# Loads of adj in the second pass made as two of four rows, in opposite order on two queues

## The chip, the cores and the metric

The kernel runs on one core of a Trainium2 chip. The metric is the device time of one execution in microseconds (us); smaller is better. All five engines of the core work side by side: TensorE (PE), VectorE (DVE), ScalarE (ACT), GpSimd (POOL) and SyncE (SP), and 16 DMA engines move data between HBM and the on-chip memory (SBUF, 128 partitions).

## The reference, cut to what matters

`adj` is 8192 x 8192 in float32 (256 MiB), `x` is 8192 x 64. Two layers are computed one behind the other, and each needs all of `adj`:

```python
# layer 0
Ax = A @ x
outer = 0.01 * sum(x * Ax, axis=1, keepdims=True)
x = layernorm(x + 1.0 - 0.1 * x - outer)
# layer 1: node_adj = edge_adj = adj, diagonal taken out
node_support = concat([(A > 0) @ h, (A < 0) @ h], axis=1)
edge_output = gru_cell(node_support, h, ...)
att = softmax over each row of where(A > 0, e_plus, NEG_INF) ...   # e_plus: one number per row
edge_support = (att * A) @ hw
node_output = gru_cell(edge_support, h, ...)
x = layernorm(x + d_edge * edge_output + d_node * node_output)
```

So `adj` has to be read twice, 268 MB each time: layer 1 needs the normalized rows of layer 0. In the second reading the products `A @ h` and `sign(A) @ h` are needed, a row of A being the contraction, which is why A is transposed on the way.

## The kernel before, in words

**First pass (`class First`, to about 700 us).** Strips of `adj` of 128 rows x 2048 columns (1 MB) are loaded by SyncE alone into a ring of 8 slots. Each partition gets one piece of 8 KB.

**Second pass (`class Fast`).** The 8192 rows are taken in K = 16 blocks of 512 rows. A block is loaded in U = 8 units of 2 MB. The ring is the same memory, now seen as SLOTS = 4 slots of 16 KB per partition. A unit `v` covers 256 rows of the block (`rows = v % 2` says which half; RH = 8 groups of Q = 32 rows) and, for each of the four groups of 32 partitions g = 0 to 3, a stretch of UC x Q = 512 columns starting at column 2048 g + 512 (v // 2). `load_unit` (L243) issues one DMA for each g: 32 partitions, each with 8 pieces of 2 KB that lie 32 rows (1 MB) apart in `adj`. It is called with the groups (0, 1) by SyncE and (2, 3) by ScalarE, so each of the two has a DMA queue of its own: q1 is SyncE's, q10 is ScalarE's. All four DMAs of a unit raise one semaphore of its slot by 16 when they end.

**The order of work round a unit.** GpSimd waits until the unit is complete (L778), and sets the diagonal to zero in it (`no_diagonal`, L780). VectorE then transposes it in 32 x 32 blocks (L912, 16 halves in a block, each 2048 elements in a partition); ScalarE takes the sign of each transposed half (L1031) into a second tile; TensorE multiplies both (L1111 the values, L1123 the signs). A slot is free again when VectorE has transposed both of its halves: SyncE waits for that (`turned`, L818) and issues its two loads of the unit four further on. ScalarE issues its two behind the instruction for the sign of halves 2 and 3 of every four (L1036). Small steps for the block before are laid between the halves: on ScalarE the copies of sums, an exponential, the tanh of the gates (L1061, L1063, L1066 ahead of half 11) and of the new state (L1071); on VectorE the steps that use them (L958 waits for L1063). Once a block SyncE issues the store of a finished result behind the loads of unit 4 (L812), on the same queue q1, and GpSimd reloads rows of h by its own queue q0 (L853).

The first four units of block 0 are loaded at the end of the first pass (L376 by SyncE, L566 by ScalarE). A second, complete version of the pass (`class Full`) calls `load_unit` too; it is run only if a check of the signs asks for it, and it is not run here.

Of the kernel before, what the change touches and what calls it, by code (L numbers as in the profile page):

```python
# [6 lines left out]
Q = 32  # L7
G = P // Q
BANK = 512
# [16 lines left out]
def carry(eng, s_carry):  # L26


    eng.sem_inc(s_carry, 1)
# [213 lines left out]
def load_unit(eng, b, prefix, k, v, groups=(0, 1, 2, 3)):  # L243


    RH, UC, GQ, slot = b["RH"], b["UC"], b["GQ"], v % b["SLOTS"]
    wide, rows = v // 2, v % 2
    raw = unit_view(b, slot).rearrange("p (f m) -> p f m", f=RH)
    for g in groups:
        eng.dma_start(  # L250
            raw[Q * g:Q * g + Q, :, :],
            b["adj"][bass.ds(k * BANK + rows * (RH * Q), RH * Q),
                     GQ * g + UC * Q * wide:GQ * g + UC * Q * (wide + 1)].rearrange(
                "(f ii) m -> ii f m", ii=Q)).then_inc(b["s_raw"][prefix][slot], 16)


def freed(v):
# [5 lines left out]
def unit_view(b, slot):  # L263

    return b["ring"][:, 2 * slot:2 * slot + 2, :].rearrange("p r m -> p (r m)")
# [59 lines left out]
class First:  # L325
# [22 lines left out]
    def sync(self, sp):  # L348
        nc, b, s = self.nc, self.b, self.s
        N, STRIP, SPT, RING, TPB, C, adj = (b[n] for n in "N STRIP SPT RING TPB C adj".split())  # L350
        for part in range(2):
            self.load_x(sp, part)

        def load(tile, strip, slot):
            sp.dma_start(b["ring"][:, slot, :], adj[bass.ds(P * tile, P), STRIP * strip:STRIP * (strip + 1)]
                         ).then_inc(self.s_strip[slot], 16)


        for slot in range(RING):
            load(slot // SPT, slot % SPT, slot)  # L360
        with nc.allow_non_contiguous_dma(reason="the diagonal, once"):
            sp.dma_start(b["dnat"][:, :], adj.rearrange("i j -> (i j)")[0:N * N:N + 1].rearrange(
                "(b p) -> p b", p=P)).then_inc(s["diagonal_loaded"], 16)
        with sp.Fori(1, C // TPB) as body:
            for slot in range(RING):

                sp.wait_ge(s["gram_free"], 2 + (body - 1) * RING + slot + 1)
                carry(sp, b["s_carry"])
                sp.wait_ge(s["signs_summed"], (body - 1) * RING + slot + 1)
                carry(sp, b["s_carry"])  # L370
                load(body * TPB + slot // SPT, slot % SPT, slot)

        for u in range(b["SLOTS"]):
            sp.wait_ge(s["gram_free"], 2 + C * SPT - RING + 2 * (u + 1))
            sp.wait_ge(s["signs_summed"], C * SPT - RING + 2 * (u + 1))
            load_unit(sp, b, "f_", 0, u, (0, 1))  # L376
# [184 lines left out]
    def first_unit(self, act, u):  # L561

        strips = self.UNITS * self.b["GROUPS"] - self.b["RING"] + 2 * (u + 1)
        act.wait_ge(self.s["signs_summed"], strips)
        act.wait_ge(self.s["gram_free"], 2 + strips)
        load_unit(act, self.b, "f_", 0, u, (2, 3))  # L566
# [205 lines left out]
def no_diagonal(nc, pool, b, prefix, k, u):  # L772

    U, UC, RH, SLOTS = b["U"], b["UC"], b["RH"], b["SLOTS"]
    start = (u % 2) * RH * Q
    raw = unit_view(b, u % SLOTS)[:, start:start + Q]
    diag = bass.AP(tensor=raw.tensor, offset=raw.offset, ap=[list(raw.ap[0]), [UC * Q + Q, RH], [1, Q]])
    pool.wait_ge(b["s_raw"][prefix][u % SLOTS], (k * (U // SLOTS) + u // SLOTS + 1) * (16 * G))  # L778
    carry(pool, b["s_carry"])
    return nc.gpsimd.tensor_tensor(  # L780
        out=diag, in0=diag,
        in1=b["not_diag"][:, bass.ds(k + (U // 2 - 1 - u // 2), 1), :].to_broadcast([P, RH, Q]), op=ALU.mult)
# [6 lines left out]
class Fast:  # L789
# [15 lines left out]
    def sync(self, sp):  # L805
        b, s, U, K = self.b, self.s, self.U, self.K
        slots = b["SLOTS"]

        def store(k):

            sp.wait_ge(s["result_ready"], k + 2)
            sp.dma_start(b["out"][bass.ds(k * BANK, BANK), :].rearrange("(b p) d -> p b d", p=P),  # L812
                         b["yo"]).then_inc(s["stored"], 16)

        def block(k, first, old):
            for u in range(slots if first else 0, U):

                sp.wait_ge(s["turned"], k * (2 * U) + freed(u))  # L818
                load_unit(sp, b, "f_", k, u, (0, 1))
                if old is not None and u == slots:  # L820
                    store(old)

        block(0, True, None)
        block(1, False, None)
        with sp.Fori(2, K) as k:
            block(k, False, k - 2)
        store(K - 2)
        store(K - 1)
        sp.wait_ge(s["stored"], 16 * (K + 1))


    def gpsimd(self, pool):
# [33 lines left out]
        def block(k, prev, old):  # L866
            for u in range(self.U):
                no_diagonal(nc, pool, b, "f_", k, u).then_inc(s["diagonal_out"], 1)
                if prev is None:
                    seam(u)  # L870
                if prev is not None and u == 1:
                    rows(prev)
                if old is not None and u == 1:
                    result(old)
# [319 lines left out]
class Full:  # L1194
# [40 lines left out]
    def gpsimd(self, pool):  # L1235
        nc, b, s = self.nc, self.b, self.s
        with pool.Fori(0, self.K) as k:
            for u in range(self.U):
                no_diagonal(nc, pool, b, "g_", k, u).then_inc(s["diagonal_out"], 1)
            pool.wait_ge(s["variance_ready"], k + 1)  # L1240
            nc.gpsimd.tensor_tensor(out=b["ls"][:, 3, :], in0=b["ls"][:, 2, :], in1=b["power"][:, 0:4],
                                    op=ALU.pow).then_inc(s["rstd_ready"], 1)
# [314 lines left out]
```

## Time and profile before

| | |
|---|---|
| time, median of 3 runs | 1611.34 us (1609.34 to 1612.04) |
| profiled execution: its own time | 1612.65 us |
| profiled execution: span | 1610.9 us |
| TensorE busy | 1403.4 us (87%) |
| VectorE busy | 1365.5 us (85%) |
| ScalarE busy | 1176.9 us (73%) |
| GpSimd busy | 214.8 us (13%) |
| moved by DMA | 550.17 MB, mean 342 GB/s |
| packets under 512 B | 52593 of 217739 |

The span is the time from the first to the last instruction of the execution that was profiled. Busy is the time in which an engine executes; issuing a DMA is not counted as busy. A packet is one contiguous piece that one DMA engine moves; the tiny write by which each DMA engine raises the semaphore at the end of a transfer is a packet of its own. The DMA share is the mean share of time in which the 16 DMA engines have a packet under way; where packets overlap it goes over 1. Rows that are cut out of one stretch name it in us from the start of the span.

### The profile page before, as it was taken

To read this page: it belongs to the slowest core of one execution; us is meant where nothing else is said; L and a number is where in the kernel's file an instruction comes from. 1 tells how busy PE (TensorE), PEld (TensorE's weight loads), DVE (VectorE), ACT (ScalarE), POOL (GpSimd) and SP (SyncE) were. 2 spreads that over 40 slices of the span, in tenths; PEclk is the share of its full clock that TensorE was granted. 3 is DMA by queue.
4 is the path that set the end of the run, shared out by engine and by line. 5 is a ranking of instruction groups with operands and counts; after the bars stand their busy time and mean duration, and the time that the engine had idled before them with its cause. 6 is when DMAs were issued, how large, how long until landed. Compare 5 with 4: busy or idle time off the path is not lost.

```text
span 1610.9 us, 21598 instructions
## 1 busy us (share of the span) xinstructions
PE 1403.4 (87%) x5814; PEld 763.9 (47%) x5814; DVE 1365.5 (85%) x1303; ACT 1176.9 (73%) x1427; POOL 214.8 (13%) x275
## 2 busy tenths in 40 slices
PE   5998887888887878749979999999999999999995
PEld 3665555555555555524434444443444444444442
DVE  2999998999898989868868888887988898889883
ACT  4988888888888888757666676667766776667662
POOL 3001010101010101021111111111111111111111
PEclk6999999999999999979999999999999999999997
DMA  9999999999999999999999999999999999999970
GB/s 270 373 423 421 410 421 409 422 410 421 410 422 408 422 410 421 376 309 320 314 303 280 305 321 304 319 311 308 313 330 318 315 309 325 318 312 316 323 224 15
DMA packets 217739, 550.17 MB, mean 342 GB/s; under 512 B 52593, under 2 KB 52609, under 8 KB 184945
## 3 DMA queue, kind: packets, MB, share of 16 engines
q1 hardware_dynamic: 127280, 405.87, 70.2%
q10 hardware_dynamic: 88320, 138.95, 29.0%
q0 software_dynamic: 2112, 5.09, 1.3%
q14 instruction: 21, 0.16, 0.0%
q8 instruction: 6, 0.10, 0.0%
HBM read 545.66 MB, written 4.19 MB: 341 GB/s over the span
## 4 chain that ended last, share of the span: by engine, by line
DMA 34%; DVE 29%; issue 16%; PE 12%; ACT 3%; ACTq 2%; DVEq 1%; POOL 1%; SPq 0%; POOLq 0%
DMA ring<-in_adj 33%; DVE ps L668 17%; DVE at L912 7%; PE ps L1111 5%; PE ps L630 3%; ACT mask L1031 2%; PE ps L1123 2%; DMA final<-in_x 2%; ACTq L250 2%; PE ps L1158 1%; POOL ring L780 1%; DVE final L951 1%; PE ps L1163 1%; DVE final L966 1%; DVE final L965 1%
## 5 line engine op out<-in xcount | busy, mean ns | idle before, releaser
L1031 ACT ACTIVATE mask<-at 128x2048 fp32r<-128x2048 uint32 x256 | 489.1, 1911 | 280.3 <-DVE at L912 279.9
L912 DVE STREAM_TRANSPOSE at<-ring 128x2048 f32<-128x2048 f32 x256 | 580.1, 2295 | 113.7 <-POOL ring L780 98.6
L630 PE MATMUL ps<-mask,parts 128*128 128x512 f32 x2048 | 543.2, 407 | 106.3 <-DVE ps L668 97.5
L668 DVE SCALAR_TENSOR_TENSOR ps<-ring,ps 128x2048 f32<-128x2048 f32 x256 | 585.7, 2299 | 46.0 <-DMA ring<-in_adj 34.5
L511 ACT ACTIVATE at<-ring 128x2048 bf16<-128x2048 f32 x256 | 489.1, 1911 | 90.1 <-DMA ring<-in_adj 85.5
L1111 PE MATMUL ps<-at,hk 128*64 128x512 f32 x2048 | 470.9, 602 | 44.6 <-DVE at L912 27.3
L630 PEld LDWEIGHTS ps<-mask,parts 128*128 128x128 f32 x2048 | 366.3, 189 | 283.3 <-DVE ps L668 212.3
L1111 PEld LDWEIGHTS ps<-at,hk 128*64 128x64 f32 x2048 | 139.0, 138 | 302.3 <-issue 290.0
L1123 PE MATMUL ps<-mask,parts 128*128 128x512 f32 x1024 | 270.1, 406 | 1.6 <-issue 0.8
L1123 PEld LDWEIGHTS ps<-mask,parts 128*128 128x128 f32 x1024 | 182.3, 188 | 139.8 <-issue 73.6
L780 POOL TENSOR_TENSOR ring<-ring,not_diag 128x256 f32<-128x256 f32 x128 | 95.7, 748 | 770.5 <-DMA ring<-in_adj 766.7
L431 POOL TENSOR_TENSOR at<-at,lsum 128x512 f32<-128x512 f32 x7 | 7.3, 1045 | 424.8 <-DVE lsum L685 424.8
L1158 PE MATMUL ps<-final,w_edge 128*64 128x512 f32 x64 | 38.4, 685 | 17.8 <-DVE final L951 17.8
L1031 ACT ACTIVATION_READ_ACCUMULATOR mask<-at (+1 forms) x256 | 48.0, 187 | 0.0
L511 ACT ACTIVATION_READ_ACCUMULATOR at<-ring 128x1 f32 x256 | 47.8, 187 | 0.0
L1159 PE MATMUL ps<-final,w_node 128*64 128x512 f32 x64 | 38.4, 685 | 0.0
L668 DVE DVE_READ_ACCUMULATOR ps<-ring,ps (+1 forms) x256 | 36.1, 141 | 0.0
L958 DVE SCALAR_TENSOR_TENSOR final<-final 128x512 f32<-128x512 f32 x16 | 11.1, 692 | 24.0 <-ACT final L1063 17.8
L644 DVE TENSOR_TENSOR mask<-ps,mask 64x512 fp32r<-64x512 f32 x16 | 10.5, 681 | 24.2 <-ACT mask L484 24.2
L1158 PEld LDWEIGHTS ps<-final,w_edge 128*64 128x64 f32 x64 | 6.6, 145 | 47.4 <-DVE final L951 30.2
L853 POOL DMA_DIRECT2D rows<-h_rows x32 | 25.2, 787 | 11.6 <-DVE final L978 8.7
L616 PE MATMUL ps<-ident,final 128*64 128x128 f32 x64 | 13.2, 392 | 14.5 <-DMA final<-in_x 14.5
(154 smaller groups left out, 643.0 us busy)
## 6 DMA issues: line engine op xcount, KB each, us to landing
ring<-in_adj SPq DMA_DIRECT2D x256, 1024.0 KB, 17.2
ring<-in_adj SPq DMA_DIRECT2D x256, 512.0 KB, 11.0
ring<-in_adj ACTq DMA_DIRECT2D x256, 512.0 KB, 12.3
rows<-h_rows POOLq DMA_DIRECT2D x32, 128.0 KB, 7.0
out<-final SPq DMA_DIRECT2D x16, 128.0 KB, 14.7
h_rows<-final ACTq DMA_DIRECT2D x7, 256.0 KB, 22.9
hk<-h_rows ACTq DMA_DIRECT2D x7, 256.0 KB, 23.9
final<-in_x ACTq DMA_DIRECT2D x2, 512.0 KB, 17.6
```

What stands on the lines that cost most here:

```text
L250: eng.dma_start(raw[Q * g:Q * g + Q, :, :], b["adj"][bass.ds(k * BANK + rows * (RH * Q), RH * Q), GQ * g + UC * Q * wide:GQ * g + UC * Q * ...
L511: nc.scalar.activation(signs[:, unit % 2, :], ring[:, unit % RING, :], ACT.Sign, accum_out=row_signs[:, unit:unit + 1]).then_inc(s["signs_ ...
L630: last = nc.tensor.matmul(ps[:, 4 * (n % 2) + i, :], pair[:, t % 2, e, :], x2[:, cols], start=e == 0, stop=e == 1)
L668: nc.vector.scalar_tensor_tensor(out=gram, in0=ring[:, i % RING, :], scalar=1.0, in1=gram, op0=ALU.mult, op1=ALU.mult, accum_out=flat[:, b ...
L780: return nc.gpsimd.tensor_tensor(out=diag, in0=diag, in1=b["not_diag"][:, bass.ds(k + (U // 2 - 1 - u // 2), 1), :].to_broadcast([P, RH, Q ...
L853: pool.dma_start(b["rows2"][:, :, e, :], block_rows).then_inc(s["staged_loaded"], 16)
L912: nc.vector.transpose(to.rearrange("p c (f q) -> p f c q", q=Q), raw[:, :, 2 * HC * (pair % 2):2 * HC * (pair % 2 + 1), :]).then_inc(s["tu ...
L1031: nc.scalar.activation(pair_view(b["mask"], half // 2)[:, :, cols], pair_view(b["at"], half // 2)[:, :, cols].bitcast(U32), ACT.Sign, accu ...
L1111: last = mm(o, h[:, c, :], b["at"][:, half % 4, cl, :], start=c < 2, stop=c >= H * HC - 2)
L1123: last = mm(ps[:, ACC_S, :], parts[:, c, :], b["mask"][:, half % MS, cl, :], start=c == 0, stop=c == H * HC - 1)
L1158: mm(ps[lo, bank, :], b["w_edge"][:, t, :], sums, start=True, stop=True)
L1159: mm(ps[hi, bank, :], b["w_node"][:, t, :], wsum, start=True, stop=True, skip_group_check=True).then_inc(s["gates"], 1)
```

## The change

Each DMA of `load_unit` is made as two, each of four of the eight pieces per partition: f = 0 to 3 (the lower rows) and f = 4 to 7 (the upper rows). For the groups 0 and 1, which SyncE loads, the lower four come first; for the groups 2 and 3, ScalarE's, the upper four. The semaphore of a slot rises by 8 x 16 for a unit instead of 4 x 16, and GpSimd waits for that.

```diff
@@ -246,12 +246,15 @@
     RH, UC, GQ, slot = b["RH"], b["UC"], b["GQ"], v % b["SLOTS"]
     wide, rows = v // 2, v % 2
     raw = unit_view(b, slot).rearrange("p (f m) -> p f m", f=RH)
+    half = RH // 2
     for g in groups:
-        eng.dma_start(
-            raw[Q * g:Q * g + Q, :, :],
-            b["adj"][bass.ds(k * BANK + rows * (RH * Q), RH * Q),
-                     GQ * g + UC * Q * wide:GQ * g + UC * Q * (wide + 1)].rearrange(
-                "(f ii) m -> ii f m", ii=Q)).then_inc(b["s_raw"][prefix][slot], 16)
+
+        for f in ((0, half) if g < G // 2 else (half, 0)):
+            eng.dma_start(
+                raw[Q * g:Q * g + Q, f:f + half, :],
+                b["adj"][bass.ds(k * BANK + rows * (RH * Q) + f * Q, half * Q),
+                         GQ * g + UC * Q * wide:GQ * g + UC * Q * (wide + 1)].rearrange(
+                    "(f ii) m -> ii f m", ii=Q)).then_inc(b["s_raw"][prefix][slot], 16)
@@ -775,7 +778,7 @@
-    pool.wait_ge(b["s_raw"][prefix][u % SLOTS], (k * (U // SLOTS) + u // SLOTS + 1) * (16 * G))
+    pool.wait_ge(b["s_raw"][prefix][u % SLOTS], (k * (U // SLOTS) + u // SLOTS + 1) * (2 * 16 * G))
```

## Rows read from the trace of the kernel before

**Rows 1.** The page: DMA queues, and the chain that ended last.

```profile
q1 hardware_dynamic: 127280, 405.87, 70.2%
q10 hardware_dynamic: 88320, 138.95, 29.0%
...
DMA 34%; DVE 29%; issue 16%; PE 12%; ACT 3%; ACTq 2%; DVEq 1%; POOL 1%; SPq 0%; POOLq 0%
DMA ring<-in_adj 33%; DVE ps L668 17%; DVE at L912 7%; PE ps L1111 5%; PE ps L630 3%; ACT mask L1031 2%; PE ps L1123 2%; DMA final<-in_x 2%; ACTq L250 2%; PE ps L1158 1%; POOL ring L780 1%; DVE final L951 1%; PE ps L1163 1%; DVE final L966 1%; DVE final L965 1%
```

**Rows 2.** Groups of instructions, 760 to 1520 us: busy | idle before, releasers.

```profile
L912 DVE STREAM_TRANSPOSE at<-ring 128x2048 f32<-128x2048 f32 x221 | 501.0, 2295 | 91.5 <-POOL ring L780 80.7 <-issue 5.0 <-PE ps L1111 3.9
L1031 ACT ACTIVATE mask<-at 128x2048 fp32r<-128x2048 uint32 x222 | 424.2, 1911 | 243.4 <-DVE at L912 243.0
...
L780 POOL TENSOR_TENSOR ring<-ring,not_diag 128x256 f32<-128x256 f32 x112 | 83.9, 749 | 631.0 <-DMA ring<-in_adj 631.0
```

**Rows 3.** Busy time by stretch; last: clock, DMA share, GB/s.

```profile
100.00:600.00 500.00, 416.22 (x1577) 280.44 (x1576) 469.81 (x437) 427.87 (x536) 40.99 (x36) 1.00 1.02 416
760.00:1520.00 760.00, 723.50 (x3188) 331.71 (x3186) 636.55 (x613) 514.91 (x594) 125.10 (x165) 0.99 1.06 312
...
1195.00:1249.50 54.50, 52.18 (x234) 24.01 (x232) 46.58 (x45) 37.67 (x44) 9.44 (x13) 1.00 1.06 317
```

**Rows 4.** DMA, 1195 to 1249.5 us: rate in 40 slices, queues, store.

```profile
GB/s 236 314 367 319 274 362 365 370 299 317 365 344 369 283 242 243 243 241 216 221 371 367 367 379 361 377 368 362 256 224 337 362 370 370 365 361 368 260 238 221
...
q1 hardware_dynamic: 4885, 8.52, 53.5%
q10 hardware_dynamic: 4398, 8.48, 50.7%
q0 software_dynamic: 96, 0.26, 1.9%
...
out<-final SPq DMA_DIRECT2D x1, 128.0 KB, 15.0
```

**Rows 5.** DMA, 1128 to 1129.25 us: both queues, no transfer ends.

```profile
DMA packets 236, 0.48 MB, mean 387 GB/s; under 512 B 0, under 2 KB 0, under 8 KB 236
```

**Rows 6.** DMA, 1138.5 to 1139.75 us: all that moves.

```profile
DMA packets 150, 0.31 MB, mean 246 GB/s; under 512 B 0, under 2 KB 0, under 8 KB 150
...
q1 hardware_dynamic: 150, 0.31, 93.0%
```

**Rows 7.** Timeline of ScalarE (start us, us), two stretches.

```profile
1122.11 1.91 ACT L1031 ACTIVATE mask<-at 128x2048 fp32r<-128x2048 uint32 x1 [1.07 <-DVE at L912]
1122.32 0.82 ACTq L250 DMA_DIRECT2D ring<-in_adj  x2
...
1124.02 0.67 ACT L1061 ACTIVATE final<-ps,brz 128x512 f32<-128x512 f32 x1
...
1137.02 0.83 ACTq L250 DMA_DIRECT2D ring<-in_adj  x2
```

**Rows 8.** DMA, 940 to 944 us: the store on q1.

```profile
q10 hardware_dynamic: 436, 0.83, 90.8%
q1 hardware_dynamic: 437, 0.14, 19.9%
```

**Rows 9.** DMA, 1129.5 to 1138 us: three transfers of each queue.

```profile
GB/s 366 395 366 308 347 357 376 386 386 386 386 386 386 386 386 386 299 318 386 376 386 376 386 395 386 386 395 357 366 347 318 357 376 376 386 386 386 395 386 366
DMA packets 1641, 3.16 MB, mean 372 GB/s; under 512 B 98, under 2 KB 98, under 8 KB 1641
```

**Rows 10.** DMA, 1115 to 1125 us: both queues, out of step.

```profile
DMA packets 1732, 3.35 MB, mean 335 GB/s; under 512 B 97, under 2 KB 97, under 8 KB 1732
```

**Rows 11.** Instructions of line 250: duration ns min/median/max.

```profile
L250 SPq DMA_DIRECT2D ring<-in_adj x222: 311/317/3026, 761.0 to 1519.8; - x111
...
L250 ACTq DMA_DIRECT2D ring<-in_adj x222: 322/347/380, 761.3 to 1519.9; - x111
```

**Rows 12.** Timeline of VectorE: the step that waits for the gate.

```profile
1125.46 0.69 DVE L958 SCALAR_TENSOR_TENSOR final<-final 128x512 f32<-128x512 f32 x1 [1.28 <-ACT final L1063]
```

## The prediction

> **What bounds the kernel now.** I read the page first [rows 1]: the chain of waits is 34% DMA, nearly all of it loads of adj into the ring, and 29% VectorE; the two fast queues q1 (SyncE's) and q10 (ScalarE's) carry the loads. The change touches only the second pass, from about 700 us on. There VectorE's transposes (L912) are busy 501 of 760 us and sit idle 91.5 us ahead of them, 80.7 of it for GpSimd's zeroing of the diagonal (L780), which itself waited 631 us for loads [rows 2]. One block of 512 adj rows takes about 54.5 us here. The DMA share is 1.06 over 760 us and over one block (above 1, since packets overlap a little), while the rate is only 312 and 317 GB/s, against 416 in the first pass at a share of 1.02 [rows 3]. So the 16 DMA engines are full, and with packets that cost more per byte. The first pass has packets of 8 KB (one row of a strip), the second of 2 KB (16 chunks of 32 columns).
>
> Within a block the rate has two levels [rows 4]: 25 of 40 slices lie at 314 to 379 GB/s, 15 at 216 to 299; by bytes 8,977 of 12,680, or 71%, moved in the upper ones. Narrow windows say what the levels are. With both queues moving loads and no transfer ending, 236 packets go in 1.25 us, 387 GB/s [rows 5]: 16 engines x 1.25 / 236 = 84.7 ns a packet and engine. With q1 alone it is 246 GB/s although ScalarE had issued two loads at 1137.02 [rows 6, 7]. And while q1 carries the store of the result, 437 packets of its own, mostly of 256 B, pass in 4 us beside 436 of q10 [rows 8]: one for one. So the queues take turns packet by packet, and a turn in which q1 brings something tiny still lasts 16 x 4 / 436 = 147 ns: one queue alone can't follow a 2 KB packet by its next any sooner.
>
> From this a block can be added up for one engine. SyncE's queue has 16 loads x 17 packets (16 of data and a tiny one that raises the semaphore; in [rows 9] 98 small ones for six transfers) and 33 of the store, 305 turns; ScalarE's has 272. 239 turns with data on both sides x 169.4 = 40.5 us; 33 turns beside the store and 33 that q1 has alone x 147 = 9.7 us; and the semaphore packets, below, 32 x 0.058 = 1.9 us. Together 52.1 of 54.5 us; GpSimd's reloads of h (1.9% of the engines' time [rows 4], 1 us) and gaps are the rest. q1 is hardly ever without a packet to carry, and therefore whatever lengthens its turns lengthens the block: I pass the cost through in full.
>
> **The change part by part.** *Twice as many transfers.* Per block 32 loads become 64, of 256 KB each; data packets stay at 2 KB, 8 an engine. What is added is one semaphore packet per engine and transfer: 32 a block and engine, 512 in 16 blocks. Its price: the window from 1129.50 to 1138.00 holds three transfers of each queue, in step (the rate dips three times, when both end together), with 98 such packets among 1641 [rows 9]. 16 x 8.5 us = 136.0 us of engine time; 1543 data packets at 84.7 ns take 130.7; 5.3 us are left for 98, 54 ns each. The turn rule gives the same another way: when one side brings one of these, the turn lasts 147 in place of 84.7 more, 62 ns lost. I take 58 ns. Where one queue runs alone the extra packet falls into time that is lost anyway, so only the 71% count: 32 x 0.71 x 0.058 = 1.3 us a block, 21 us over 16 blocks. Bounds: at least 0 (all hidden under the other queue's data); at most, if the whole distance between 84.7 ns and the 335 GB/s of a stretch where the queues are out of step (1635 data packets in 10 us; 160 - 138.5 = 21.5 us over 97) [rows 10] is due to them, 222 ns each and 80 us.
>
> *Order of the rows.* SyncE takes f = 0 to 3 first, ScalarE f = 4 to 7. Before, queues in step read the same adj rows 16 KB apart; after, rows 128 apart (4 MB). No row shows this relation by itself. In step 372 GB/s including the semaphores, out of step 335 [rows 9, 10]: the relation of the two streams can matter by up to 10%, and being on the same rows is the faster case there. One in step of four rows lies somewhere between; typical upper slices are at 362 to 371 [rows 4]. I take nothing, and bounds of +-2% of the two-queue time (about 40 us a block): +-13 us in all.
>
> *Issue.* SyncE and ScalarE issue four in place of two. Issuing a load costs 317 and 347 ns [rows 11]; two take 0.82 us [rows 7], so one follows another by about 0.48 and four take 1.8 us (0.82 + 2 x 0.48). SyncE does nothing else; its store, queued behind the loads of unit 4, is issued 1 us later, behind a queue that has over 10 us of work (its landing takes 15.0 us [rows 4]). On ScalarE, queued behind the issue are the next sign, and once a block the gates. The issues run while the engine executes: the sign at 1122.11 lasts 1.91 us, the issue runs from 1122.32 to 1123.14, and the tanh of the gates starts at 1124.02, when the sign ends [rows 7]. Four end at about 1124.1: 0.1 to 0.3 us late, and VectorE's L958 waits for that gate (1.28 us there [rows 12]). 0 to 5 us in all; I take 1, since ScalarE has 243 us of waiting before its signs [rows 2]. If this cover went, 8 x 1 us a block would stand on the path of the signs.
>
> *Finer order of descriptors.* q10 stands empty while its loads are already issued: between 1138.50 and 1139.75 nothing of the two loads issued at 1137.02 moves [rows 6, 7]. It looks as if transfers were set up in order of issue across the queues, so that smaller ones let the other queue in sooner. But q10 has slack (272 turns against 305), and a hole filled now is one opened later; only q1's own small gaps are worth something. I take 0.3 us a block back, 5 us.
>
> *Semaphore.* GpSimd waits for 128 in place of 64 on the same last packets; no cost.
>
> **The sum.** 1612.65 us for the profiled execution (span 1610.9) + 21 + 1 - 5 = 1629.7; it lay 1.3 us above the median of 1611.34, so 1628 us, 1.0% slower.
>
> The Trainium skill (DMA: Bandwidth & Descriptors, Issuing engines are not separate DMA queues) says that issuing from several engines only saves issue time. If that held here, a queue alone would move as much as two, and the extra packets would cost their own width alone, next to nothing: 1613 us. The trace disagrees for 2 KB packets (246 against 387 GB/s), and agrees for those of 8 KB, where q1 alone reaches 416 [rows 3].
>
> **Rivals.**
> - *The finer order is what counts.* The holes of both queues close and the two streams stop disturbing each other. The block can fall at most to the turns that must be paid, 52.1 + 1.3 us, and 2% from the row order, 52.6: 1.9 us a block, 30 us, so 1581; half of it, 1597. For it: the holes in [rows 6]; against it: q1 has nearly none, and it has the longer list.
> - *Nothing.* The extra packets fall beside the other queue's data, and a gain of some us cancels them: 1609 to 1614. For it: some transfers do end without a dip of the rate; against it: the 54 ns of the in-step stretch.
> - *Row order hurts.* Rows 4 MB apart make both streams slower by 2% on top: 1628 + 13 = 1641; as slow as the out-of-step stretch and with extra packets at their upper bound, 1690.
> - *A fixed cost per transfer.* If setting up a transfer, not its bytes, fills part of a queue's time: a load occupies its queue for at most 54.5 / 16 = 3.4 us, of which 512 KB at half of 387 GB/s are 2.7; 0.7 us x 16 = 11 us a block, 1790 us. Against it: three transfers in 8.5 us at 372 GB/s leave no room for it [rows 9].
>
> By the skill (same page, Bandwidth: at least 1 MiB per DMA; Anatomy of one DMA: 2.0 us + bytes / 436e3) a load of 512 KB would take 3.2 us and one of 256 KB 2.6, and if a queue paid this in full, 32 x 2.6 = 83 us a block, +460 us. The in-step stretch shows that the fixed part overlaps.
>
> **How the numbers follow.** Slower as forecast (1616 to 1645) 0.52, row order or more on top 0.10, fixed cost 0.02, nothing 0.13, finer order gains 0.23: faster 0.23, within 0.2% 0.13, slower 0.64. What a measurement can tell here is 0.2%, 3 us. Range for 8 in 10: from 1596 (half of the first rival) to 1650; the likeliest case's own range is 1616 to 1645.
>
> **What would show it.** q1 and q10 each carry 4,096 more packets, all tiny. Before the second pass nothing moves. In it the upper slices fall from 362 to 371 GB/s to some 350 to 358, the lower ones stay, and a block takes 55.5 us. VectorE's idle time before L912 grows by the same amount, its busy time does not. Wrong: the block gets shorter with upper slices at 370 or more (then the order of rows pays); a tanh of L1061 starting over 0.5 us after the sign before it (then ScalarE's issue counts); upper slices unchanged but fewer lower ones (then the holes mattered after all).

## The result: 1.1% slower, and the profile after

Beside the kernel before, the changed kernel took 1628.52 us (median of 4, 1617.18 to 1636.99) against 1610.34 us; ratio 1.0107, 95% interval 1.0071 to 1.0143. Run again on another occasion with three of the experiments it took 1631.26 us (median of 6) against 1608.59: 1.0142 (1.0108 to 1.0176). Forecast were 1628 us, a range of 1596 to 1650, and slower with a chance of 0.64. In two of the experiments below the device was in a slower state in some executions (act_only 3 of 7, split_parts 1 of 6); their medians are over all executions, their ratios over the others.

The page of the profiled execution, whose own time was 1628.49 us. First its span, then packets in all, then the queues; a queue's columns are packets, MB, share of the 16 engines' span.

```profile
span 1626.8 us, 23006 instructions
...
DMA packets 225932, 550.22 MB, mean 338 GB/s; under 512 B 60784, under 2 KB 60800, under 8 KB 193136
...
q1 hardware_dynamic: 131376, 405.88, 70.0%
q10 hardware_dynamic: 92416, 138.97, 29.5%
q0 software_dynamic: 2112, 5.09, 1.3%
```

Against [rows 1] q1 and q10 carry 4,096 packets more each and only 0.01 to 0.02 MB more: the semaphore packets of the 512 extra transfers. Packets under 512 B went from 52593 to 60784. The next view is busy time by stretch (last three columns: clock, DMA share, GB/s) and answers to [rows 3]; its third row is one block.

```profile
100.00:600.00 500.00, 416.11 (x1576) 280.17 (x1575) 469.50 (x435) 426.95 (x535) 40.92 (x36) 1.00 1.02 416
760.00:1520.00 760.00, 713.05 (x3135) 325.61 (x3136) 629.21 (x600) 511.29 (x588) 123.16 (x163) 0.99 1.06 308
1202.00:1257.50 55.50, 52.71 (x235) 24.24 (x235) 46.48 (x46) 37.57 (x44) 8.45 (x12) 1.00 1.06 307
```

The first pass is what it was, 416 GB/s. In the second the DMA share is again 1.06 and the rate 308 in place of 312 GB/s: packets are under way for as large a share of the time as before, and 1.3% less is moved. The granted clock of TensorE is 0.99 in both kernels and can't be the cause. One block, to be laid beside [rows 4]:

```profile
GB/s 235 266 329 345 247 284 329 335 332 332 331 328 332 337 248 236 243 288 241 210 329 340 344 341 345 341 341 338 337 213 242 338 340 345 338 337 340 338 319 242
...
q1 hardware_dynamic: 5123, 8.50, 53.6%
q10 hardware_dynamic: 4545, 8.27, 51.0%
...
out<-final SPq DMA_DIRECT2D x1, 128.0 KB, 14.3
```

27 of 40 slices lie at 319 to 345 GB/s, 13 at 210 to 288. So there is more time with both queues at work (27 slices against 25), at a lower rate.

One block could be chance. The same can be counted over the whole stretch from the packet records of the trace: 760 to 1520 us are cut into bins of 0.5 us, and a bin is one of both queues if q1 and q10 each start at least 12 packets of 2 KB in it (while q1 carries the store, q10 counts as alone). The last column is the mean time from one block's first transpose to the next, over 12 blocks from about 870 us (860 us in pool_store and pool_store_split). The last five kernels are those of the experiments below.

| kernel | profiled execution, us | share of time with both queues | GB/s in it | us a block |
|---|---|---|---|---|
| before | 1612.65 | 77% | 335 | 54.4 |
| after | 1628.49 | 82% | 324 | 55.2 |
| pool_store | 1586.53 | 91% | 333 | 52.9 |
| pool_store_split | 1610.23 | 90% | 323 | 54.3 |
| sp_only | 1646.33 | 75% | 324 | 56.7 |
| half_dose | 1636.12 | 82% | 323 | 55.5 |
| quarter_both | 1655.73 | 86% | 312 | 57.0 |

With 6 or 20 packets as the mark each share moves by 3 to 9 points and each rate by 3 to 7 GB/s, and the differences that are used here stay. The split does two things: both queues together get slower, 335 to 324 GB/s, and they are at work together more of the time, 77 to 82%. By itself the slower rate would cost some 24 us (an estimate: the bins of both queues hold 82% of the bytes of 16 blocks of 54.4 us). The profiled executions differ by 15.8 us, so some 8 us came back.

Groups of instructions from 760 to 1520 us, beside [rows 2]; the last row is the step that waits for the gates:

```profile
L915 DVE STREAM_TRANSPOSE at<-ring 128x2048 f32<-128x2048 f32 x219 | 496.3, 2295 | 99.0 <-POOL ring L783 91.5 <-PE ps L1114 3.2 <-issue 2.1
L1034 ACT ACTIVATE mask<-at 128x2048 fp32r<-128x2048 uint32 x219 | 418.5, 1912 | 244.8 <-DVE at L915 244.3 <-issue 0.2
...
L783 POOL TENSOR_TENSOR ring<-ring,not_diag 128x256 f32<-128x256 f32 x109 | 80.7, 741 | 627.2 <-DMA ring<-in_adj 627.2
...
L961 DVE SCALAR_TENSOR_TENSOR final<-final 128x512 f32<-128x512 f32 x14 | 9.7, 692 | 22.6 <-ACT final L1066 22.6
```

VectorE's idle time before the transposes (now L915) rose from 91.5 to 99.0 us, that behind GpSimd's zeroing from 80.7 to 91.5, with two transposes fewer in the same 760 us. Its busy time for one is the same, 2295 ns. ScalarE's wait before the signs hardly moved, 243 to 244 us. The gate step waited 22.6 us for ScalarE. In the same view of the kernel before it is this row:

```profile
L958 DVE SCALAR_TENSOR_TENSOR final<-final 128x512 f32<-128x512 f32 x14 | 9.7, 692 | 17.9 <-ACT final L1063 16.6 <-PE ps L1159 1.3
```

16.6 to 22.6 us in 14 blocks: 0.43 us a block, and 0.34 us if the step's whole wait is taken (17.9 to 22.6 us). ScalarE's timeline in one block of the changed kernel (start us, us) shows why, beside [rows 7]:

```profile
1182.74 1.91 ACT L1034 ACTIVATE mask<-at 128x2048 fp32r<-128x2048 uint32 x1 [1.07 <-DVE at L915]
1182.95 1.79 ACTq L253 DMA_DIRECT2D ring<-in_adj  x4
...
1184.88 0.69 ACT L1064 ACTIVATE final<-ps,brz 128x512 f32<-128x512 f32 x1
1185.46 0.68 ACT L1066 ACTIVATE final<-ps,bhn 128x512 f32<-128x512 f32 x1
```

The four issues start 0.2 us into the sign, last 1.79 us and end at 1184.74; the sign ends at 1184.65 and the first tanh starts at 1184.88, 0.23 us late, where it followed at once before.

### The profile page after: what moved, and what is told of

It reads as the page before. It is cut to its first block, busy times and chain, and to the rows that moved or that the text cites. A ratio compares the mean times of both kernels' runs of the same rounds, so it can differ in the third digit from the quotient of the medians.

```text
span 1626.8 us, 23006 instructions
## 1 busy us (share of the span) xinstructions
PE 1403.8 (86%) x5814; PEld 762.3 (47%) x5814; DVE 1366.3 (84%) x1303; ACT 1178.1 (72%) x1427; POOL 213.5 (13%) x275
## 4 chain that ended last, share of the span: by engine, by line
DMA 37%; DVE 29%; issue 16%; PE 8%; SPq 4%; ACTq 3%; ACT 1%; DVEq 1%; POOL 1%; POOLq 0%
DMA ring<-in_adj 35%; DVE ps L671 15%; DVE at L915 9%; ACTq L253 3%; SPq L253 3%; PE ps L1114 3%; PE ps L633 2%; DMA final<-in_x 2%; PE ps L1161 1%; POOL ring L783 1%; PE ps L1126 1%; DVE final L954 1%; PE ps L1166 1%; DVE final L969 1%; DVE final L968 1%
## 5 line engine op out<-in xcount | busy, mean ns | idle before, releaser
L915 DVE STREAM_TRANSPOSE at<-ring 128x2048 f32<-128x2048 f32 x256 | 579.8, 2294 | 123.7 <-POOL ring L783 111.9
```

The source lines that it names most:

```text
L915: nc.vector.transpose(to.rearrange("p c (f q) -> p f c q", q=Q), raw[:, :, 2 * HC * (pair % 2):2 * HC * (pair % 2 + 1), :]).then_inc(s["tu ...
```

## Experiments

The first theory is that of the forecast: a semaphore packet of its own for each transfer costs the 16 engines 54 to 62 ns while both queues move loads, and nothing else about the change counts. It came with two ideas on the queues: that q1, with the store on it, sets the length of a block, and that a lone queue is slow because it can't follow a 2 KB packet by its next. Rivals: the order of the rows in HBM, and ScalarE's issue time. All times are against the kernel before in the same session.

| kernel | median us | before us | ratio (95% interval) |
|---|---|---|---|
| both_lower | 1632.74 | 1608.59 | 1.0151 (1.0101 to 1.0202) |
| sp_only | 1631.75 | 1608.59 | 1.0133 (1.0095 to 1.0170) |
| act_only | 1645.42 | 1608.59 | 1.0149 (1.0101 to 1.0196) |
| after_again | 1631.26 | 1608.59 | 1.0142 (1.0108 to 1.0176) |
| half_dose | 1621.03 | 1611.47 | 1.0052 (1.0016 to 1.0087) |
| quarter_both | 1652.29 | 1611.47 | 1.0233 (1.0163 to 1.0303) |
| split_parts | 2181.88 | 1612.15 | 1.3553 (1.3497 to 1.3608) |
| pool_store | 1583.10 | 1612.15 | 0.9815 (0.9785 to 0.9845) |
| pool_store_split | 1604.56 | 1612.15 | 0.9950 (0.9927 to 0.9973) |
| sp_all | 1996.26 | 1612.15 | one run |
| swap_same | 1915.19 | 1611.47 | one run |
| swap_opposite | 1812.19 | 1611.47 | 1.1219 (1.1132 to 1.1305) |

**The order of the rows: both_lower.**

```diff
-        for f in ((0, half) if g < G // 2 else (half, 0)):
+        for f in (0, half):
```

> Both queues split their loads, and both take the lower four rows first (only the order of the changed kernel is undone). If the extra semaphore packets are the cause, the time stays at that of the changed kernel, 1628 us (1620 to 1636). If the opposite order of the rows is the cause, it goes back to 1610 to 1614 us; if the opposite order was a gain that hid part of the cost, it rises above 1636.

> The changed kernel itself beside the three others on the same chip: 1.0 to 1.1% above the kernel before, 1626 to 1630 us.

With the order undone the loss stays: 1.0151, and 1.0142 for the changed kernel itself in the same session. The order is not the cause, and is no gain that hides a part; the intervals leave it up to some 0.6% either way.

**Which queue: sp_only and act_only.** In the loop over `g` the number of pieces depends on the group:

```diff
+        n = 2 if g < G // 2 else 1        # sp_only
+        n = 1 if g < G // 2 else 2        # act_only
+        for f in range(0, RH, RH // n):
```

> Only SyncE's loads (queue q1, which also carries the store) are made as two; ScalarE's stay whole. Theory 1, engine time: every semaphore packet costs the 16 engines some 58 ns wherever it is, so half the cost, 1618 to 1621 us. Theory 2, turns of the fuller queue: q1 is never empty and each packet of its own is a turn it has to wait for, so the whole cost is here: 1626 to 1634 us. Rival, ScalarE's issue time: ScalarE issues no more than before, so 1610 to 1613 us.

> Only ScalarE's loads (queue q10, which has slack) are made as two; SyncE's stay whole. Theory 1, engine time: half the cost, 1618 to 1621 us. Theory 2, turns of the fuller queue: nothing or next to nothing, 1609 to 1614 us. Rival, ScalarE's issue time: the whole cost, 1624 to 1630 us, with the signs and the gates' tanh late in the timeline.

Neither theory held whole. sp_only excludes ScalarE's issue as the main cause: ScalarE issues no more than before there, and 1.3% are lost. act_only excludes that only the fuller queue counts. But each costs as much as both together, with half the extra packets. That needed a kernel with as many extra packets, in balance:

**Dose: half_dose and quarter_both.**

```diff
+        n = 2 if g % 2 == 0 else 1        # half_dose: one of each queue's two
+        n = 4                             # quarter_both
```

> Each queue makes only the first of its two loads of a unit as two (groups 0 and 2): half as many extra semaphore packets as the changed kernel, and the same number on both queues, unlike the two kernels that split on one queue alone. If the packets cost engine time and the one-sided kernels paid extra for the imbalance: 0.5 to 0.9% above before, 1617 to 1624 us. If any splitting triggers the whole loss: 1.2 to 1.6%.

> All loads made as four of two rows: three times the extra semaphore packets of the changed kernel, 96 a block and engine. Engine time of 58 ns in 71 of 100: 63 us, 1665 to 1680 us, VectorE waiting for loads. Rival, ScalarE's issue: eight issues of 0.48 us are 3.8 us behind a sign of 1.9 us, and its sequencer is late for the next sign on half of the halves; above 1700 us then.

In balance the loss goes with the number: 256 extra transfers 8.4 us (1611.47 x 0.0052; by its interval 3 to 14 us), 512 of them 17 to 23 us (1.0107 and 1.0142), 1,536 of them 37.5 us. Each transfer adds one packet to each engine, so this is 33, 34 to 45 and 24 ns for each; the forecast's 58 ns at 71% are 41. The third dose is under the 63 us forecast, so the price of one falls as transfers get smaller. The rate of both queues tells the same: from 335 to 324 GB/s a 2 KB packet takes an engine 3.3 ns longer, which is 53 ns for each extra semaphore packet, since there is one more to every 16; at three times the dose it is 38 ns, from half_dose some 116 ns (estimates, and half_dose's profiled execution took 15 us more than its median). So a fixed price for each packet is not shown. What is shown is that more and smaller transfers lower the rate of both queues together, and that part of it comes back, since a queue is alone for less of the time (23% of the time before, 14% in quarter_both). ScalarE's issue did not take over even with eight in a row (above 1700 us was its mark). half_dose lies under both one-sided kernels with intervals that don't overlap (1.0087 against 1.0095 and 1.0101), though all three have the same number of extra packets: splitting on one queue alone costs about 0.8 to 1% more. The table of shares points to where it goes: sp_only and half_dose have the same rate with both queues (324 and 323 GB/s), but in sp_only both are at work for 75% of the time and in half_dose for 82%. The one-sided split pays the lower rate and gets nothing back. Each of these two executions was some 15 us above its kernel's median, so this is a reading and not a proof, and why the queues are together less isn't shown.

**The store elsewhere: pool_store and pool_store_split.** GpSimd issues the store right behind the multiplication that makes the result, and waits for it at the end of the block:

```diff
-                if old is not None and u == slots:
-                    store(old)                       # SyncE, q1
...
+            pool.wait_ge(s["result_ready"], k + 2)   # GpSimd, q0
+            pool.dma_start(b["out"][bass.ds(k * BANK, BANK), :]..., b["yo"]).then_inc(s["stored"], 16)
```

> Loads whole, as before; the store of a block's result is issued by GpSimd on q0 in place of SyncE on q1 (it waits for its predecessor at the end of a block). If q1, as the fuller queue, sets the length of a block by its turns (305 against 272), taking 33 away gives up to 3.4 us a block: 1555 to 1585 us. If the loads' cost lies in the engines or in the holes of q10 whatever q1 carries: 1600 to 1612 us.

> The same store on q0, with the loads made as two in opposite order as in the changed kernel. If the cost of a semaphore packet is engine time (58 ns each, 71 of 100 in two-queue stretches), it stays: 1.0 to 1.6% above pool_store. If splitting hurts only by lengthening the queue that also has the store, it is within 0.4% of pool_store.

pool_store is 1.85% faster than the kernel before, 1583.1 us, and beats both kernels. So the store counts. But its place is not all that changed: on q0 the same 128 KB go as 32 pieces of 4 KB and not as 512 of 256 B (in the whole execution 44400 packets under 512 B against 52593), and they land 6.5 us after the issue and not 14.7. No run keeps the small pieces off q1, or puts large ones on it, so the gain can't be divided between the two. With loads made as two it is 21.5 us slower, 1.4%: the split costs about as much when q1 is no longer the fuller queue. In the table of shares this pair is the cleanest: the time with both queues stays (91 and 90%), their rate falls from 333 to 323 GB/s, and a block takes 1.4 us more. Groups of instructions of pool_store, 760 to 1520 us, and below them its DMA over 400 us:

```profile
L906 DVE STREAM_TRANSPOSE at<-ring 128x2048 f32<-128x2048 f32 x230 | 521.2, 2295 | 65.3 <-POOL ring L780 50.9 <-PE ps L1104 7.0 <-issue 4.7
```

```profile
DMA packets 66857, 129.80 MB, mean 324 GB/s; under 512 B 4255, under 2 KB 4255, under 8 KB 66857
...
q1 hardware_dynamic: 32803, 63.23, 51.6%
q10 hardware_dynamic: 32902, 63.42, 51.1%
q0 software_dynamic: 1152, 3.15, 2.9%
```

The transposes' idle time is down from 91.5 us, q1 and q10 now carry the same (32803 and 32902 packets), and the rate is 324 GB/s, over these 400 us and over 760 to 1520 us, against 312 [rows 3].

**Fewer partitions in a transfer: split_parts.**

```diff
+        for p in (0, Q // 2):
+            eng.dma_start(raw[Q * g + p:Q * g + p + Q // 2, :, :], ...[p:p + Q // 2, :, :])
```

> All loads made as two again, but by partitions (16 partitions with all eight rows each) and not by rows: as many semaphore packets as in the changed kernel, the pieces of a partition in the old order. If the number of transfers is the cause: 1626 to 1636 us, and the rate of stretches with both queues some 3% under that of the kernel before. If runs of four rows, or the relation of rows between the queues, are the cause: 1607 to 1614 us.

Both expectations missed by a third of the time: 2181.88 us. The number of packets is that of the changed kernel, their size too. DMA from 900 to 1300 us:

```profile
GB/s 163 163 142 177 193 150 206 156 195 178 170 167 138 192 158 114 165 192 190 193 192 151 206 207 163 192 188 190 194 194 171 175 202 165 194 194 193 197 194 181
DMA packets 41096, 71.45 MB, mean 179 GB/s; under 512 B 6766, under 2 KB 6766, under 8 KB 41095
...
q10 hardware_dynamic: 19410, 35.36, 52.7%
q1 hardware_dynamic: 21300, 35.04, 52.4%
```

Both queues are at work with a share of 52 to 53% each, and still only 179 GB/s pass: packets take longer. Neither the number of packets nor that of queues explains it; what differs is that a transfer goes to 16 partitions in place of 32. This cast doubt on the turns, too.

**One queue alone: sp_all.** `load_unit(sp, b, "f_", k, u)` with all four groups, and no loads by ScalarE.

> Whole loads, all four of a unit issued by SyncE on q1, none by ScalarE. If one queue can't follow a 2 KB packet by its next sooner than in 147 ns (246 GB/s), a block takes 68 us of data and 3 to 5 of store and semaphores: 1860 to 1940 us, and the rate in the second pass lies at 230 to 246 GB/s throughout. If issuing engines only save issue time: 1605 to 1625 us.

Its DMA from 900 to 1300 us, and its row from 760 to 1520 us:

```profile
GB/s 217 219 219 219 220 220 226 216 215 216 216 216 218 218 222 217 217 217 217 218 219 220 222 216 216 216 216 216 220 224 217 216 215 215 216 216 219 222 217 215
DMA packets 47329, 87.18 MB, mean 218 GB/s; under 512 B 5406, under 2 KB 5406, under 8 KB 47329
...
q1 hardware_dynamic: 46849, 85.87, 105.2%
```

```profile
760.00:1520.00 760.00, 568.51 (x2194) 242.69 (x2192) 439.27 (x414) 359.08 (x409) 90.37 (x119) 0.85 1.07 217
```

1996 us, 56 us above the range, at 218 GB/s and nearly without variation. The last row is the stretch of [rows 3]: the DMA share is 1.07 at 217 GB/s, as it was 1.06 at 312. So a share above 1 does not tell that the 16 engines give what they can; a packet that waits for something else counts as under way too. That issuing from two engines is only a matter of issue time (the Trainium skill, DMA: Bandwidth & Descriptors, Issuing engines are not separate DMA queues) is not so for these transfers. But turns and a limit on the side of SBUF both give such a number. What tells them apart is which groups go together:

**Which groups share a queue: swap_same and swap_opposite.**

```diff
-    load_unit(sp, ..., (0, 1))   load_unit(act, ..., (2, 3))
+    load_unit(sp, ..., (0, 2))   load_unit(act, ..., (1, 3))     # swap_same
+    load_unit(sp, ..., (0, 2))   load_unit(act, ..., (3, 1))     # swap_opposite
```

> Whole loads; SyncE takes groups 0 and 2, ScalarE 1 and 3. Two theories of why a lone queue reaches only 217 to 246 GB/s. Turns: a queue can't follow a 2 KB packet by its next sooner; then nothing changes here, 1605 to 1615 us. SBUF side: the 32 partitions of a load reach only half of the ports, groups 0 and 1 one half, 2 and 3 the other; then both queues in step crowd one half, the two-queue rate falls from 370 towards 220 to 300 GB/s and the time lies between 1700 and 2000 us.

> Whole loads; SyncE takes groups 0, then 2, ScalarE 3, then 1. Turns: 1605 to 1615 us. SBUF side: opposite halves while the queues are in step, the same half when they are out of step by a transfer, so between the kernel before and swap_same: 1615 to 1800 us.

DMA of swap_same from 900 to 1300 us:

```profile
DMA packets 52005, 96.27 MB, mean 241 GB/s; under 512 B 5710, under 2 KB 5710, under 8 KB 52005
...
q1 hardware_dynamic: 27030, 47.66, 52.5%
q10 hardware_dynamic: 24399, 47.03, 52.2%
```

The same transfers, the same packets, two queues, only other partners: 1915 us, and 1812 where the partners are opposite only in step (12 us over its range). Both queues have packets under way (52% each) and move 241 GB/s together. The turns fall as the reason of the slow lone queue. The side of SBUF fits all these runs: partitions 0 to 63 (groups 0 and 1) share one half of the paths into SBUF, 64 to 127 the other, and a half takes some 220 to 240 GB/s. In the kernel before SyncE has the one half to itself and ScalarE the other; together they move 387 GB/s, and a lone one 246 [rows 5, 6]. One rival is left: a group also fixes the columns of adj that are read. Queues in step were 16 KB apart in HBM before and are 8 KB apart in swap_same, and no run changes the partitions without the columns. The Trainium skill (SBUF — State Buffer, Door 1: The DMA port swizzle) has this rule: 16 ports, chosen by bits 2 to 4 and 6 of the partition number, adding 32 stays on the same port. By it 32 partitions reach 8 ports; its fabric ceiling of 435 GB/s over 16 ports would give 218 for 8, an estimate, and sp_all has 218; the short stretch of [rows 6], 246, and swap_same, 241, lie above it. For 16 partitions, 4 ports a queue and 8 for both, it would be 218 too; split_parts has 179, below it.

## Why the prediction was right, and where it wasn't

- **What bounds the second pass: the loads, right; full engines, not shown.** The rate fell from 312 to 308 GB/s and VectorE's idle time behind the loads grew by 10.8 us. But the prediction took the DMA share of 1.06 for full engines, and sp_all has 1.07 at 217 GB/s.
- **Price of a transfer, 58 ns at 71%: right in size.** The term was 21 us, the whole sum 17 us; the two medians give 18.2 and 22.7 us for the whole. On top of pool_store, where the time with both queues stays the same, it is 21.5 us, and 1.4 us a block where 1.3 were forecast. It is not a fixed price for each packet: the doses give 8.4, 17 to 23 and 37.5 us.
- **Why a turn costs that: not shown.** The derivation from turns agreed with the 54 ns read off the in-step stretch [rows 9], but its ground, a lone queue that can't follow up sooner, fell with swap_same, and the counting of only the 71% is left without its reason. The prediction put the lone queue's rate down to packets of 2 KB, since the first pass has 416 GB/s with 8 KB; but those strips also go to 128 partitions, and swap_same changes the rate with packets of 2 KB alone.
- **The block added up from turns, 52.1 of 54.5 us: the agreement proves little.** It counts 239 turns with data on both sides. Up to 32 of them have a semaphore packet on one side, and these were added once more. By the rule's own numbers the least is 207 x 169.4 + 98 x 147 ns = 49.5 us. The 21 us don't rest on this; the floor of the first rival, 1581 us, does.
- **Full pass through, since q1 is the fuller queue: right for this change, the reason not shown.** pool_store gains 29 us, as such a queue would, but it also makes the pieces of the store larger. act_only loses 1.5% on the queue with slack, and pool_store_split pays in full with both queues equal. So in these kernels the cost passes through whichever queue holds the packet.
- **Order of the rows, taken as nothing: right** (both_lower).
- **ScalarE's issue, 1 us of 0 to 5: not settled.** The tanh is 0.23 us late, as forecast (0.1 to 0.3), and the gate step's wait behind ScalarE grew by 6.0 us in 14 blocks. How much of that reaches the end isn't shown: sp_only has no further issue on ScalarE and is as slow.
- **Finer order gives 5 us back: right in kind, some 8 us by the trace.** Both queues are at work together for 82% of the time in place of 77%. The mechanism that was named, transfers set up in order of issue, was not tested. That the sum came out within 1 us of the first median is partly luck: two terms of opposite sign (21 and 5 us forecast, some 24 and 8 read from the trace) were each a few us too small, and the second session gave 22.7 us where the sum was 17.
- **The signature: half right.** Upper slices fell to 328 to 345 GB/s (one at 319), not to 350 to 358, and there are more of them; the lower ones stayed, with a mean of 246 GB/s in both; the product is the forecast one (a block of 55.5 us at 307 GB/s). A level read from one block held queues in step, which is not a fixed state: the kernel before has 372 in one stretch and 335 in another [rows 9, 10].

## What to carry to other kernels

Where loads set the time and both queues are at work, further transfers have a price even if they move no further byte: here 33 to 45 ns of all 16 engines for one more transfer (24 where each load was made as four), 1.1 to 1.4% for making 512 loads as 1,024. A lone queue that is slow is not yet a property of queues: look which partitions its transfers write, and change partners before believing in a mechanism. Before blaming full engines, look whether the share of DMA time is any lower where less is moved; here it was not. A store once a block, 128 KB in pieces of 256 B on a queue of loads, is worth moving: on GpSimd's queue, in pieces of 4 KB, it gave back 1.85%, more than the change cost.

## What the runs showed of the hardware that was not expected

- Loads of 32 partitions from one queue move 218 GB/s, from two queues on partitions 0 to 63 and 64 to 127 up to 387 [rows 5], from two queues that in step write the same 64 partitions 241 (swap_same, mean of 400 us).
- Loads of 16 partitions, 2 KB pieces, two queues: 179 GB/s, and 35.5% more time for the whole kernel.
- The same store of 128 KB goes as 256 B packets from SyncE's queue and as 4 KB packets from GpSimd's, and lands after 14.7 and 6.5 us.
- A DMA share of 1.07 goes with 181 GB/s (split_parts), 217 (sp_all) and, at 1.06, 324 (pool_store), all over 760 to 1520 us.
- Splitting the loads of one queue alone costs more (1.3 and 1.5%) than splitting half of the loads of each (0.5%), with the same number of transfers. In the traces both queues are then together for less of the time; why is open.
